# Fused AdaLN transformer block: bias table directly behind its products, FFN weight scales in three pieces among the first maxima

### What is the reference?

```python
# x: (32, 512, 256); 16 heads of 16; FFN width 704
mod = (silu(c) @ wmod).reshape(32, 6, 1, 256)
sa, ca, ga, sb, cb, gb = (mod[:, i] for i in range(6))
ga = (2 * (ga >= 0) - 1) * maximum(abs(ga), 0.25)      # gb likewise
h = layernorm(x) * (1 + ca) + sa
q, k, v = h @ Wq + bq, h @ Wk + bk, h @ Wv + bv        # per head
scores = q / 4 @ k.T + 8 * rel_bias[bucket(mem - ctx)]
x = x + ga * (softmax(scores) @ v @ Wo + bo)
h = layernorm(x) * (1 + cb) + sb
# fp4_linear: both operands are rounded to FP4 in blocks of 16:
#   scale = maximum(max(abs(block)) / 6, 1e-12)
#   block = round_to_grid(block / scale) * scale
x = x + gb * fp4_linear(silu(fp4_linear(h, w_gate)) * fp4_linear(h, w_up), w_down)
```

### Which lines change?

The scales are computed by a function with the index of one weight matrix, called behind the maxima of three positions of iteration -1: (5, 1), (6, 2) and (7, 3). The split of the output weights, with the negation of two scales, is a function of its own and is called at (12, 2). The copies of the bias table so follow directly on the modulation and bias tables. GpSimd's divisions ("products" with the inverse scales) move from slots 0, 1, 2 to 8, 9, 11, and ScalarE's Squares and floor additions from slots 5, 6, 9 to 10, 12, 14, all in iteration -1.

```diff
+SCALES_AT = ((5, 1), (6, 2), (7, 3))
...
-                        if not it.steady and n == -1 and (s, j) in ((5, 0), (6, 0), (9, 0)):
-                            k = (5, 6, 9).index(s)
+                        if not it.steady and n == -1 and (s, j) in ((10, 0), (12, 0), (14, 0)):
+                            k = (10, 12, 14).index(s)
...
-            def weight_scales():
+            def weight_scales(k):
 
                 dve.wait_ge(ffn_loaded, 80)
-                for k in range(3):
-                    wstep(v.tensor_reduce(amax_w[k], ...), f"amax{k}")
-                    wstep(v.tensor_scalar(amax_w[k], ...), f"scale{k}")
-                    wstep(v.reciprocal(inv_w[k], amax_w[k]), f"inv{k}")
+                wstep(v.tensor_reduce(amax_w[k], ...), f"amax{k}")
+                wstep(v.tensor_scalar(amax_w[k], ...), f"scale{k}")
+                wstep(v.reciprocal(inv_w[k], amax_w[k]), f"inv{k}")
+
+            def split_output_weights():
+
                 for k in range(2):
                     wstep(v.tensor_scalar(amax_w[k], amax_w[k], -1.0, None, ALU.mult), f"neg{k}")
                 wstep(v.tensor_copy(w_o_h[:], w_o_raw), "oh")
...
                         reduce_max(it, s, j)
+                        if n == -1 and (s, j) in SCALES_AT:
+                            weight_scales(SCALES_AT.index((s, j)))
+                        if n == -1 and (s, j) == (12, 2):
+                            split_output_weights()
...
                     mod_and_bias_tables()
-                    weight_scales()
                     band_table()
...
-                    if (n, s) == (-1, k):
+                    if (n, s) == (-1, (8, 9, 11)[k]):
                         after(pool, w_dve, 0, f"inv{k}")
```

More of the change, by code:

```diff
@@ L1053, in wstep @@
                 after(dve, w_dve, 0, name)
-            def weight_scales():
+            def weight_scales(k):
                 dve.wait_ge(ffn_loaded, 80)
-                for k in range(3):
-                    wstep(v.tensor_reduce(amax_w[k], w_nat[k].rearrange("p (a b) -> p a b", b=BLK), AX.X, ALU.max,
-                                          apply_absolute_value=True), f"amax{k}")
-                    wstep(v.tensor_scalar(amax_w[k], amax_w[k], 1.0 / 6.0, 1e-12, ALU.mult, ALU.max), f"scale{k}")
-                    wstep(v.reciprocal(inv_w[k], amax_w[k]), f"inv{k}")
+                wstep(v.tensor_reduce(amax_w[k], w_nat[k].rearrange("p (a b) -> p a b", b=BLK), AX.X, ALU.max,
+                                      apply_absolute_value=True), f"amax{k}")
+                wstep(v.tensor_scalar(amax_w[k], amax_w[k], 1.0 / 6.0, 1e-12, ALU.mult, ALU.max), f"scale{k}")
+                wstep(v.reciprocal(inv_w[k], amax_w[k]), f"inv{k}")
+            def split_output_weights():
                 for k in range(2):
```

### What did one profiled run look like?

One profiled execution on the slowest core, in us unless ns is written; L12 is line 12 of the kernel. 1 busy time (PEld: TensorE's weight loads), 2 busy tenths in 40 slices (PEclk: granted clock), 3 DMA queues, 4 the chain that ended last, 5 costly groups with the idle time before them and its releaser, 6 DMA issues.

```text
span 3249.7 us, 67047 instructions
## 1 busy us (share of the span) xinstructions
PE 3103.0 (95%) x22916; PEld 1932.2 (59%) x22916; DVE 2745.2 (84%) x7909; ACT 2140.3 (66%) x3518; POOL 1816.2 (56%) x2169
## 2 busy tenths in 40 slices
PE   4899999999999999999999999999999999999985
PEld 2446666666666666666666666666666666666555
DVE  6778888888888888888888888888888888888865
ACT  4567666666666666666766666666666676676552
POOL 4525556555555555555655555556555555555455
PEclk7899999999999999999999999999999999999997
DMA  8344344244244333334424324424433433443200
GB/s 183 71 74 79 71 84 79 56 81 71 68 84 83 68 70 66 77 75 84 77 59 76 76 66 84 82 64 75 68 73 79 84 71 64 76 73 62 42 22 14
DMA packets 199937, 236.25 MB, mean 73 GB/s; under 512 B 25664, under 2 KB 178400, under 8 KB 199568
## 3 DMA queue, kind: packets, MB, share of 16 engines
q1 hardware_dynamic: 199600, 231.96, 36.2%
HBM read 162.74 MB, written 67.31 MB: 71 GB/s over the span
## 4 chain that ended last, share of the span: by engine, by line
PE 82%; ACT 6%; issue 5%; DVE 5%; POOL 1%; DMA 0%; DVEq 0%; POOLq 0%; ACTq 0%; SPq 0%
PE ps_x L702 33%; PE rings L673 14%; PE ps_o L691 13%; PE rings L656 13%; PE rings L659 5%; ACT probs L851 1%; PE ps_x L746 1%; ACT x_in L834 1%; DVE hq_l L1158 1%; DVE rings L1105 1%; ACT h_h L834 1%; ACT hq_h L966 1%; PE ps_x L767 1%; PE ps_x L752 1%; PE ps_x L759 1%
## 5 line engine op out<-in xcount | busy, mean ns | idle before, releaser
L1105 DVE CUSTOM_DVE_ANT_0 rings<-rings,band_z 128x512 f32<-128x512 f32 x2048 | 1403.1, 690 | 65.9 <-PE rings L673 59.2
L851 ACT ACTIVATE probs<-rings 128x1024 f32<-128x1024 f32 x1024 | 1050.1, 1025 | 532.9 <-PE rings L659 526.0
L673 PE MATMUL rings<-k_rows,q_half 120*128 120x512 bf16 x2048 | 792.2, 387 | 42.0 <-DVE row_max L1105 40.5
L656 PE MATMUL rings<-q_half,k_rows 121*128 121x512 bf16 x2048 | 701.9, 383 | 13.9 <-ACT probs L851 9.9
L659 PEld LDWEIGHTS rings<-rev,band_t 128*128 128x128 f16 x5632 | 409.3, 98 | 298.9
L691 PE MATMUL ps_o<-probs,values 128*32 128x512 f32 x4096 | 545.5, 605 | 0.0
L673 PEld LDWEIGHTS rings<-k_rows,q_half 120*128 120x128 bf16 x2048 | 196.7, 96 | 525.5 <-DVE row_max L1105 424.3
L659 PE MATMUL rings<-rev,band_t 128*128 128x64 f16 x5632 | 500.3, 192 | 0.0
L702 PE MATMUL ps_x<-w_gu_h,xq_h 128*128 128x512 f32 (+1 forms) x768 | 357.5, 465 | 1.1 <-DVE xq_l L1150 1.1
L1399 POOL TENSOR_TENSOR hidden<-hidden,inv 128x704 f32<-128x704 f32 x128 | 178.4, 1394 | 318.4 <-DVE inv L1144 318.4
L1204 DVE SCALAR_TENSOR_TENSOR tanh<-tanh,ps_x 128x256 f32<-128x256 f32 (+1 forms) x384 | 152.1, 396 | 172.3 <-ACT tanh L962 171.5
(11 more groups left out here) (187 smaller groups left out, 6723.5 us busy)
## 6 DMA issues: line engine op xcount, KB each, us to landing
parts_dram<-parts SPq DMA_DIRECT2D x128, 384.0 KB, 2.3
q_half<-parts_dram SPq DMA_DIRECT2D x384, 128.0 KB, 4.4
k_rows<-parts_dram SPq DMA_DIRECT2D x384, 128.0 KB, 7.1
mod_rows<-mod_rows_dram SPq DMA_DIRECT2D x32, 640.0 KB, 3.8
x_in<-in_x SPq DMA_DIRECT2D x32, 512.0 KB, 4.3
x_mid<-in_x SPq DMA_DIRECT2D x128, 128.0 KB, 2.0
out<-x_mid SPq DMA_DIRECT2D x128, 128.0 KB, 2.3
probs<-in_wmod SPq DMA_DIRECT2D x1, 1536.0 KB, 6.4
```

The source lines that it names most:

```text
L656: mm(ps_s[:, bank, :], kr[0:ROW_MAX + 1, h, k0:k0 + P], qr[0:ROW_MAX + 1, :], start=True, stop=False)
L673: mm(ps_m[:, bank, :], q_of(b, h)[0:ROW_MAX, j * P:(j + 1) * P], k_rows[par][0:ROW_MAX, h, :], start=True, stop=True).then_inc(mscores_rea ...
L851: A(prob_pair(s, j), ps_s, ACT.Exp).then_inc(exp_done, 1)
L1105: v.tensor_tensor_reduce(ps, ps, band_z[:, bias:bias + S], 1.0, LOWEST, ALU.add, ALU.max, row_max[:, par, 4 * h + j:4 * h + j + 1]).then_i ...
```

### What were the times without the change?

| | before |
|---|---|
| time, median of 3 | 3253.53 us (3251.29 to 3253.67) |
| time of the profiled execution | 3251.56 us |
| its span | 3249.7 us |
| busy: TensorE, VectorE, ScalarE, GpSimd | 95%, 84%, 66%, 56% |
| the same between 35 and 58 us | 6.32, 22.24, 5.73, 13.67 us of 23 |
| TensorE granted clock 0-35, 35-58, 58-80, 80-110, 110-150 us | 0.85, 0.63, 0.66, 0.68, 1.00 |

### What was predicted before the run?

TensorE was taken to pace the steady batches, VectorE's chain of waits the setup and the first batch's maxima. Gains of 7 + 1 = 8 us gave 3253.5 - 8 = 3245.5 us; predicted 3245.8 us, range 3242.0 to 3250.0 us.

### What happened to the run time?

About level: a run takes 0.18% less time than it did.

The changed kernel took 3246.47 us (median, 3244.42 to 3249.16), against 3253.11 us (3250.38 to 3254.74) for the kernel before in the same rounds. The ratio is 0.9982 with a 95% interval of 0.9976 to 0.9988: 5.9 us faster by the ratio. The profiled execution took 3244.53 us.

A forecast was written before the change was run, and what follows sets the result against it.

The forecast's parts named there:

- second term of its sum: First batch's maxima: cost of the scale pieces netted against the moved Squares and GpSimd's last division, about 1 us gained.
- the relief from the late divisions and Squares: Between the transposes: two pairs of Square and floor addition, 3.0 us each, and GpSimd's last division leave the path.
- The strongest way to slower: First batch: 18 us of moved VectorE work paid again, transfers win only 7 us, about 3264 us; slower by over 0.2%: 0.05.
- the first term: Setup: with the bias table earlier, the first maximum waits only for the replicated rows and comes about 7 us earlier.
- the 0.2% that most of the chance was put above: Whole kernel time: faster by over 0.2% was given chance 0.6, within 0.2% 0.35.

### Why the predicted time came out right and the second term of its sum wrong

**The main cause.** The first maximum is VectorE's first row maximum of the first batch, the first softmax ScalarE's first exponential; "by the ratios" goes by the ratio of times measured in the same rounds. Three effects add up to the measured 5.9 us. Seen at the first softmax, in the order in which the runs add them to the kernel before: moving GpSimd's divisions and ScalarE's Squares to later slots brings it from 110.53 to 100.52 us (10.0 us; that kernel alone ran 10.4 us faster). Putting the bias table ahead, with the scales in the idle time behind it and the split of the output weights later, brings it to 97.52 us (3.0 us more; 1.0 us by the ratios, within their intervals). Spreading the scales over three places among the maxima puts it back to 104.71 us (7.2 us lost; 5.5 us by the ratios). The late divisions and Squares are thus the largest gain, and the pieces give most of it back.

TensorE's clock has a part in this that no run separates. Between first maximum and first softmax its mean granted clock was 0.68 before, 0.69 with the Squares alone moved, 0.76 with the divisions moved too, 0.76 with the scales in the idle time and 0.70 in the changed kernel. For the same matmuls it was busy for 34.2, 34.1, 32.0, 31.8 and 33.9 us. So up to some 2 us of the gain by the divisions, and of the cost of the pieces, can have come through the clock; the 3.8 us of the Squares did not.

**What held.** The table was to begin near 38.5 us and end near 43.5 us: it ran from 38.76 to 43.46 us. The first maximum was to wait for the replicated rows until 54.5 to 55.5 us: TensorE started at 55.26 us behind an 8.4 us wait on that transfer, and the changed kernel with this transfer issued 7.75 us later started 8.0 us later and lost the whole gain (ratio 1.0005 to the kernel before). The first maximum came 6.4 us earlier where 7 were forecast. The steady batches passed the gain on: 5.8 us at the first softmax, 5.9 us in the time. The split of the output weights took 1.7 us in its new place and cost little: with it there and the scales in the idle time, the stretch from first maximum to first softmax took 41.8 us, against 42.1 us with no VectorE work moved at all.

**What failed.** The prediction netted the pieces against the relief from the late divisions and Squares at 1 us gained; it was 0.6 us lost. Both terms were too small (a cost of some 4 us and so a relief of some 5). About half of the 8.5 us of scale work was to be hidden in VectorE's idle times; the pieces cost 7.0 us (stretch of 48.8 against 41.8 us). The idle times it counted on at the two transposes were largely made by the work that the change moves away. VectorE's first maximum behind each transpose, in the kernel before; behind the second with the Squares alone moved; and, with everything moved and no piece among the maxima, behind both transposes and behind the Q product:

```profile
68.43 0.70 DVE L1105 CUSTOM_DVE_ANT_0 rings<-rings,band_z 128x512 f32<-128x512 f32 x1 [1.85 <-PE rings L673]
...
74.87 0.70 DVE L1105 CUSTOM_DVE_ANT_0 rings<-rings,band_z 128x512 f32<-128x512 f32 x1 [2.76 <-PE rings L673]
```

```profile
73.89 0.70 DVE L1105 CUSTOM_DVE_ANT_0 rings<-rings,band_z 128x512 f32<-128x512 f32 x1 [0.70 <-PE rings L673]
```

```profile
60.85 0.70 DVE L1108 CUSTOM_DVE_ANT_0 rings<-rings,band_z 128x512 f32<-128x512 f32 x1
...
64.56 0.70 DVE L1108 CUSTOM_DVE_ANT_0 rings<-rings,band_z 128x512 f32<-128x512 f32 x1 [0.36 <-PE rings L674]
...
71.15 0.70 DVE L1108 CUSTOM_DVE_ANT_0 rings<-rings,band_z 128x512 f32<-128x512 f32 x1 [2.91 <-PE rings L674]
```

At the first transpose a wait of 1.85 us is gone; at the second it fell from 2.76 to 0.70 and to 0.36 us; at the Q product it had been 4.29 us. From first maximum to first softmax VectorE was idle for 15.0 us before (48.2 less 33.3 us busy), and with everything moved and no piece among the maxima for 7.6 us (41.8 less 34.2 us). The changed kernel puts 9.0 us of pieces there and is still idle for 5.8 us (48.8 less 43.0 us), so only 1.8 us of them are hidden. The relief and the hiding place were largely one and the same time, counted twice. Only the third place kept an idle time (2.91 us, TensorE's Q product), and there a piece cost 1.6 us. With the divisions and Squares moved alone the relief was 6.1 us behind the first maximum (48.2 to 42.1 us), of which the Squares made 3.8 us.

**What was not seen.** The prediction took the 17.9 us of VectorE's block (scales and split) as its own work. It was 13.2 us with the divisions away: GpSimd's divisions, which ran from 45.99 us on, and the GpSimd work that they pushed back slowed VectorE's last steps there by 4.7 us. So the first maximum came 3.9 us earlier (58.41 against 62.30 us) without touching VectorE's order. In the change this effect is hidden, since the block no longer stands there.

**The strongest way to slower** was that all 18 us would be paid again among the maxima. In its new places the same work took only 10.7 us (9.0 for the pieces, 1.7 for the split), and of it 7.0 us were paid; that is less than the 13.0 us that the two other moves brought at the first softmax.

That the number is so close (3245.8 us against 3246.47) is in part luck. The sum gave 8 us and 5.9 us were measured: the first term was 0.6 us too large and the second 1.6 us. The error of the second stayed small because its two parts, cost and relief, were each too small and nearly cancel. Besides, the number was put 0.3 us above its own sum (3245.5 us), and the kernel before came out 0.4 us faster than the 3253.5 us it started from. The gain, 0.18% (interval 0.12 to 0.24%), lies just below the 0.2% that most of the chance was put above.

### What carries over to other kernels?

Idle time in a trace belongs to what causes it: where a change removes the cause and also wants to use the idle time, count it once. Work that fits an idle time that a fixed transfer makes was free here (9.2 us of scales behind the table left the first maximum where it was, 55.72 against 55.90 us), while the same work between steps that wait for each other in turn cost most of its length (7.0 of 9.0 us). Before moving a slow block, see which of its steps are slow because of a neighbour engine; moving the neighbour's work can be worth more, as the 3.9 us at the first maximum show.

### What did the runs show of the hardware that was not expected?

GpSimd's elementwise work slows some VectorE steps and not others. With GpSimd at work, a cast of 128x512 took 1.29 instead of 0.43 us, a subtraction with two SBUF inputs 3.17 instead of 0.69 us; in the changed kernel the scaling of 128x88 took 1.11 us, and in the kernel with the scales behind the table, with GpSimd idle, 0.21 us. The slowed steps end together with the GpSimd instruction beside them or just behind it: in the kernel before, the two negations at 48.85 us (the first division ends at 48.79), the cast at 50.18 us (GpSimd at 49.90), the subtraction at 53.39 us (the second division at 52.84). So in these rows what a step loses follows from how long GpSimd still works, not from its own length. The maxima, which read PSUM and the bias table, kept their pace of 0.65 us. VectorE and GpSimd in the changed kernel (their timelines), while GpSimd works without a gap from 83.20 to 86.9 us (the next maximum starts at 85.05 us):

```profile
83.76 0.73 DVE L1108 CUSTOM_DVE_ANT_0 rings<-rings,band_z 128x512 f32<-128x512 f32 x1
...
84.41 0.73 DVE L1108 CUSTOM_DVE_ANT_0 rings<-rings,band_z 128x512 f32<-128x512 f32 x1
```

```profile
83.20 1.15 POOL L1337 TENSOR_TENSOR parts<-proj,parts 128x512 bf16<-128x512 f32 x1
84.31 2.58 POOL L1304 TENSOR_TENSOR hidden<-hidden,x_mid 128x1408 f32<-128x1408 f32 x1
```
